# A state-space layer with a gated feed-forward layer: the mix of k as two products, the residual as turns, new orders

**Profile.** How to read it: one execution, slowest core, us unless ns; L and a number is a source line. 1 busy time by engine, 2 the same in 40 slices (tenths; PEclk the granted TensorE clock), 3 DMA queues, 4 the chain that set the end, 5 groups by cost and what they waited for, 6 DMA issues and landing times.

```text
span 973.4 us, 15457 instructions
## 1 busy us (share of the span) xinstructions
PE 897.7 (92%) x4830; PEld 695.1 (71%) x4830; DVE 906.3 (93%) x921; ACT 851.6 (87%) x2060; POOL 885.5 (91%) x392
## 2 busy tenths in 40 slices
PE   7676787999999999999999999999999999999997
PEld 4345475777877677786777688776868778788886
DVE  2799999999999999999999999999999999999765
ACT  3486888999999999998999999999999999988855
POOL 1689999999999989999999989999999998999970
PEclk9798787999999999999999999999999999999999
DMA  6426553465455626355454635556353644544320
GB/s 192 169 89 216 198 199 127 152 238 177 174 219 195 231 101 248 139 197 197 195 196 160 252 113 200 193 196 240 150 196 133 238 165 184 215 174 156 130 76 23
DMA packets 51472, 171.44 MB, mean 176 GB/s; under 512 B 5440, under 2 KB 32576, under 8 KB 35136
## 3 DMA queue, kind: packets, MB, share of 16 engines
q1 hardware_dynamic: 50576, 170.44, 47.8%
q10 hardware_dynamic: 816, 0.02, 0.0%
HBM read 153.15 MB, written 9.44 MB: 167 GB/s over the span
## 4 chain that ended last, share of the span: by engine, by line
PE 51%; ACT 26%; DVE 16%; issue 7%; DMA 0%; DVEq 0%; ACTq 0%
PE w_ps L1276 13%; PE w_ps L1283 10%; PE y_ps L1267 8%; ACT da_ps L646 8%; DVE da_ps L1018 6%; PE w_ps L1292 5%; PE w_ps L1295 5%; DVE hg L1018 4%; ACT h_tok L596 3%; DVE hg L1025 3%; PE w_ps L1360 3%; PE w_ps L1301 3%; ACT xres L850 2%; ACT h_tok L582 2%; ACT xn_tok L582 2%
## 5 line engine op out<-in xcount | busy, mean ns | idle before, releaser
L530 POOL TENSOR_TENSOR dbx<-u,b_ring 128x1024 f32<-128x1024 f32 x255 | 599.3, 2382 | 14.9 <-DVE da_ps L1018 6.4
L646 ACT ACTIVATE da_ps<-delta,a_neg 128x512 f32<-128x512 f32 x512 | 343.1, 685 | 17.4 <-DVE hg L1025 10.6
L543 POOL TENSOR_TENSOR hg<-hg,c_ring 128x1024 f32<-128x1024 f32 x123 | 292.5, 2378 | 18.1 <-ACT carry L652 17.9
L1267 PEld LDWEIGHTS y_ps<-ident,hg 128*128 128x128 f32 x2048 | 233.8, 143 | 43.9 <-issue 28.7
L1267 PE MATMUL y_ps<-ident,hg 128*128 128x128 f32 x2048 | 255.1, 276 | 10.3 <-POOL hg L543 10.3
L1018 DVE TENSOR_TENSOR_SCAN da_ps<-da_ps,carry,dbx 128x512 f32<-128x512 f32 x200 | 245.7, 1272 | 2.5 <-ACT da_ps L646 2.5
L1018 DVE TENSOR_TENSOR_SCAN hg<-da_ps,carry,dbx 128x512 f32<-128x512 f32 x184 | 224.9, 1267 | 5.8 <-ACT da_ps L646 5.4
L1025 DVE TENSOR_TENSOR hg<-da_ps,c_ring 128x1024 f32<-128x1024 f32 x132 | 160.9, 1219 | 8.4
L1018 DVE TENSOR_TENSOR_SCAN da_ps<-da_ps,dbx 128x512 f32<-128x512 f32 x64 | 75.5, 1215 | 1.9 <-ACT da_ps L646 1.7
L1018 DVE TENSOR_TENSOR_SCAN hg<-da_ps,dbx 128x512 f32<-128x512 f32 x64 | 75.3, 1210 | 2.1 <-ACT da_ps L646 1.9
L1276 PE MATMUL w_ps<-xnT,w_in 128*128 128x512 f32 x120 | 58.3, 631 | 4.8 <-DVE zs L1054 4.5
(11 more groups left out here) (194 smaller groups left out, 1339.4 us busy)
## 6 DMA issues: line engine op xcount, KB each, us to landing
c_ring<-bc_rows_dram SPq DMA_DIRECT2D x64, 1024.0 KB, 4.7
b_ring<-bc_rows_dram SPq DMA_DIRECT2D x63, 1024.0 KB, 6.3
xres<-in_L_attn_x_in_dram SPq DMA_DIRECT2D x16, 512.0 KB, 4.8
x_tok<-in_L_attn_x_in_dram SPq DMA_DIRECT2D x15, 512.0 KB, 5.9
res<-xn_tok SPq DMA_DIRECT2D x15, 512.0 KB, 3.2
out_dram<-r_out SPq DMA_DIRECT2D x15, 512.0 KB, 3.2
bc_rows_dram<-bc_rows SPq DMA_DIRECT2D x16, 64.0 KB, 6.4
w_in<-in_L_attn_W_in_dram SPq DMA_DIRECT2D x2, 256.0 KB, 4.5
```

The costliest lines, as they stand in the source:

```text
L530: pool.tensor_tensor(dbx[:, n % X_RING, :, :], u[:, ip, :, :], b.to_broadcast([P, KH, LC]), ALU.mult).then_inc(s["dbx_done"], 1)
L543: pool.tensor_tensor(part, part, c_of(n).to_broadcast([P, KH, LC]), ALU.mult).then_inc(s["g_pool"], 1)
L646: act.activation(da_of(n, h), delta[:, ip, h, :], ACT.Exp, scale=a_neg[:, h, n:n + 1]).then_inc(s["da_ready"], 1)
L1267: last = pe.matmul(y_tok[:, b, h * P:(h + 1) * P], hg[:, n % H_RING, h, b * P:(b + 1) * P], ident[:, :], is_transpose=True, start=n == 0 a ...
```

**Old kernel.**

- median of 3 runs: 975.38 us (974.22 to 981.02)
- profiled execution: 975.23 us
- its span: 973.4 us
- mean granted TensorE clock: 0.974
- TensorE busy: 897.7 us (92%), 4830 instructions
- TensorE weight loads: 695.1 us (71%)
- VectorE busy: 906.3 us (93%), 921 instructions
- ScalarE busy: 851.6 us (87%), 2060 instructions
- GpSimd busy: 885.5 us (91%), 392 instructions
- chain that ended last: PE 51%, ACT 26%, DVE 16%, issue 7%

**Reference program.**

```python
x = L0_attn_x_in                                  # (4, 2048, 256)
# attention part, on n = layernorm(x)
xz = n @ W_in;  x1, z = xz[..., :D], xz[..., D:]
proj = x1 @ W_x                                   # delta_raw, B (16), C (16)
delta = softplus(delta_raw @ W_dt + b_dt)
dA = exp(delta * A);  dBx = (delta * x1) * B      # per channel and each of 16 states
h_t = dA_t * h_(t-1) + dBx_t;  y_t = sum_states(h_t * C_t)
y = (y + x1 * D_param) * silu(z) @ W_out
res = y + n                                       # the residual is the normed input
x = x + layernorm(res) * ln_g + ln_b
# feed-forward part, on h = layernorm(x), h_prev = h shifted by one token
xr = mu_r * h + (1 - mu_r) * h_prev
xk = mu_k * h + (1 - mu_k) * h_prev
out = x + sigmoid(xr @ W_r.T) * (square(relu(xk @ W_k.T)) @ W_v.T)
```

**Patch.** The mix of k is no longer made as data: TensorE makes k as the sum of two products, mu_k * W_k with h and (1 - mu_k) * W_k with h shifted by one token. The closing chunk keeps the mix as data and loads and turns an unscaled W_k for it. The residual is no longer copied by DMA: the transposed normed input is kept for three chunks in a ring, and TensorE turns it back into the bank of wo by accumulating transposes. The normed input in tokens has one buffer in place of two. All tables of turns and banks are new; the split of the last chunk is another with as many columns.

```diff
+XN_RING = 3
-LAST_SPLIT = [0, 5, 6, 11, 12]
+LAST_SPLIT = [0, 2, 5, 6, 12]
-ACT_TURN = dict(prev=0, norm1=3, xnT1=4, xnT0=4, hT1=5, bc=6, hT0=7, sp=10, k0=11, z0=11, sum1=12, gT0=13, z1=14,
-                sq1=15, gT1=18, tanh=19, ln_exp=20, rs1=21, x0=21, x1=22, sq21=23, sq20=23, rs2=23, k1=24, square=25,
-                sum30=26, sum31=27, sum3_set=28, sq3=28, rs3=29, ev0=31, ev1=31, norm3=31)
-VEC_TURN = dict(mix1=6, mix0=8, gate=8, z0=12, z1=16, u0=20, u1=22, x21=25, x20=25, v0=31, v1=31)
-PE_TURN = dict(hT0=0, hT1=1, xnT1=1, xnT0=1, bc=1, dt0=2, dt1=2, k0=2, z0=4, z1=5, gT0=5, r0=6, r1=6, gT1=6, x1=7,
-               x0=7, wo1=7, wo0=7, k1=7, xa1=9, xa0=9, v0=12, v1=12, xo0=12, xo1=12, xD=14)
+ACT_TURN = dict(norm1=2, prev=4, hT1=4, xnT1=4, hT0=4, xnT0=4, bc=6, k0=8, sp=10, z0=11, sum1=12, z1=13, sq1=15,
+                tanh=15, gT0=18, ln_exp=19, gT1=19, rs1=21, x0=21, x1=22, sq21=23, sq20=23, rs2=23, k1=25, square=26,
+                sum30=26, sum31=28, sum3_set=28, sq3=28, rs3=29, ev0=31, ev1=31, norm3=31)
+VEC_TURN = dict(gate=10, z0=12, z1=16, u0=21, u1=22, x21=25, x20=25, v0=29, v1=31)
+PE_TURN = dict(hT0=0, xnT1=1, xnT0=1, hT1=2, dt0=2, bc=2, dt1=2, k0=2, z0=2, z1=2, r0=3, r1=3, gT0=4, x1=6, x0=6,
+               gT1=6, wo1=7, wo0=7, k1=7, xa0=8, xa1=9, v0=10, v1=11, xo0=11, xo1=12, xD=13)
...
-                sp.dma_start(res[:, :, :], xn_tok[:, par, :, :]).then_inc(s["res_set"], 16)
...
-                    act.activation(xk[:, m, 1:LC + 1], b[:, :], ACT.Copy, scale=omk[:, m:m + 1])
-                    act.activation(h_of[:, m, 1:LC + 1], b[:, :], ACT.Copy).then_inc(mixed_prev[m], 1)
+                    act.activation(h_of[:, m, 1:LC + 1], b[:, :], ACT.Copy).then_inc(read_sem(t, f"{mark}hT{m}"), 1)
...
-                def mix(m, mark, c):
-
-                    b = bank(t, f"{mark}hT{m}")
-                    need(dve, mixed_prev[m], c + 2)
-                    part = xk[:, m, 0:LC]
-                    dve.scalar_tensor_tensor(part, b[:, :], muk[:, m:m + 1], part, ALU.mult,
-                                             ALU.add).then_inc(read_sem(t, f"{mark}hT{m}"), 1)
...
+            def residual_into(out, i, v):
+
+                for b in range(2):
+                    tokens = slice((2 * v + b) * P, (2 * v + b + 1) * P)
+                    for k in range(KH):
+                        pe.matmul(by_block(out)[:, b, k * P:(k + 1) * P], xnT_of(i)[:, k, tokens], ident[:, :], is_transpose=True,
+                                  start=b == 0 and k == 0, stop=False, skip_group_check=True)
+
+            def k_by_channel(out, cols):
+
+                for k in range(KH):
+                    pe.matmul(out, w_kT[:, k, cols], h_of[:, k, 1:LC + 1], start=k == 0, stop=False)
+                for k in range(KH):
+                    last = pe.matmul(out, w_k_prev[:, k, cols], h_of[:, k, 0:LC], start=False, stop=k == KH - 1)
+                return last
...
-                        need(pe, s["res_set"], 16 * t)
-                        for b in range(2):
-                            pe.matmul(by_block(out)[:, b, :], ident[:, :], res[:, 2 * m + b, :], start=b == 0, stop=False,
-                                      skip_group_check=True)
+                        residual_into(out, t - 1, m)
...
-                        last = project(out[:, :], w_kT, xk[:, :, 0:LC], cols)
+                        last = k_by_channel(out[:, :], cols)
...
+                turn_last(w_k_bank, w_k_raw, "w_k_loaded", "w_k_turned")
+                turn_last(w_r_bank, w_r_raw, "w_r_loaded", "w_r_turned")
```

More of the change, by code:

```diff
@@ L50 @@
[L50 to L59, removed]
@@ new lines @@
+VEC_HEAD = dict(u0=10, second=14, u1=17, small=22, ffn=25)
+PE_HEAD = dict(xnT0=0, xnT1=2, dt0=3, x0=3, bc=3, x1=9, ffn=9, dt1=9, z0=12, z1=12)
+ACT_TAIL = dict(hT1=0, hT0=0, prev=0, k1=2, gT1=3, gT0=6, tanh=9, sq20=11, sq21=11, rs2=11, k0=12, square=12,
+                sum31=13, sum30=14, sum3_set=14, sq3=15, rs3=16, norm3=16, late_prev=17, ev1=18, late_hT1=19,
+                late_hT0=20, ev0=22, late_k0=24, late_k1=26, late_square=27, late_tanh=28, late_ev1=29, late_ev0=31)
+VEC_TAIL = dict(gate=3, x21=12, x20=13, v0=15, v1=17, late_v0=31, late_v1=31)
@@ L67 @@
+PE_TAIL = dict(hT0=0, hT1=1, gT0=2, k1=2, r0=3, wo0=3, gT1=3, wo1=3, k0=3, xa1=3, r1=3, xa0=4, xD=5, v0=5, v1=6,
+               xo1=7, xo0=7, late_hT1=8, late_hT0=9, late_k1=10, late_k0=11, late_r0=12, late_r1=13, late_v0=13,
+               late_v1=14, late_xo1=15, late_xo0=15)
+TAIL_BANK = dict(v1=1, gT1=0, late_r1=2, late_v0=1, late_hT1=2, r1=2, r0=0, k1=2, v0=0, hT0=1, late_v1=0, late_r0=0,
+                 gT0=1, hT1=2, wo0=1, wo1=0, late_k1=1, k0=2, late_k0=0, late_hT0=1)
 W_BANKS = 3
@@ L216, in mamba_rwkv_layer @@
         ln_rs = {ln: sem(f"ln{ln}_rs") for ln in sq}
-        mixed_prev = [sem(f"mixed_prev{m}") for m in range(KH)]
         x2_ready = [sem(f"x2_ready{v}") for v in range(2)]
@@ L329, in mamba_rwkv_layer, with xnT_of @@
         w_r_bank = work[2][:, :].rearrange("p (k n) -> p k n", k=KH)
+        w_k_raw, w_k_last = [b_ring[:, 0, KH + m:KH + m + 1, :].rearrange("p a (k n) -> p (a k) n", k=KH) for m in range(2)]
+        w_k_bank = work[1][:, :].rearrange("p (k n) -> p k n", k=KH)
+        def xnT_of(i):
+            return xnT_ring[:, i % XN_RING, :, :]
         stats = spare[:, 0, 0:6 * TB].rearrange("p (j s) -> p j s", j=TB)
@@ L485, in step @@
                         need(sp, s["dbx_done"], NS * LAST + GN * (GROUPS - 1))
+                        sp.dma_start(w_k_raw, halves(W_k)).then_inc(s["w_k_loaded"], 16)
                         sp.dma_start(w_r_raw, halves(W_r)).then_inc(s["w_r_loaded"], 16)
@@ L768, in step @@
                         if pre and at(f"xnT{m}"):
-                            from_pre(f"xnT{m}", xnT[:, m, :])
+                            from_pre(f"xnT{m}", xnT_of(t + 1)[:, m, :])
                     for mark, c in ended(t, end, late):
                         if at(mark + "prev"):
-                            for m in range(KH):
-                                need(act, mixed_prev[m], c + 1)
+                            act.wait_ge(s["before_set"], 1)
                             if mark:
                                 need_all_ready(act, t, ["k0", "k1", "r0", "r1"])
-                            act.activation(mixed[:, :, :, 0], mixed[:, :, :, LC], ACT.Copy,
+                            act.activation(h_of[:, :, 0], h_of[:, :, LC], ACT.Copy,
                                            scale=0.0 if c % CPB == 0 else 1.0).then_inc(s["prev_done"], 1)
@@ L917, in close @@
                 for m in range(KH):
-                    act.wait_ge(mixed_prev[m], NT)
-                act.activation(xk[:, :, 0], xk[:, :, LC], ACT.Copy).then_inc(s["first_share"], 1)
-                for m in range(KH):
+                    act.activation(xk[:, m, 0:1], h_of[:, m, LC:LC + 1], ACT.Copy, scale=omk[:, m:m + 1]).then_inc(s["first_share"], 1)
                     act.activation(xr[:, m, 0:1], xr[:, m, LC:LC + 1], ACT.Copy, scale=omr[:, m:m + 1]).then_inc(s["first_share"], 1)
-                act.wait_ge(s["first_share"], 1 + KH)
+                act.wait_ge(s["first_share"], 2 * KH)
                 kept(0)
@@ L926, in close @@
                 norm2(1)
+                act.wait_ge(s["w_k_turned"], 1)
+                act.activation(w_k_last, w_k_bank, ACT.Copy).then_inc(s["w_k_set"], 1)
                 norm3(0)
@@ L945, in _ @@
             dve.memset(eps[:, :], EPS).then_inc(s["flags_done"], 1)
-            for m in range(KH):
-                dve.memset(mixed[:, :, m, LC:LC + 1], 0.0).then_inc(mixed_prev[m], 1)
+            dve.memset(h_of[:, :, LC:LC + 1], 0.0).then_inc(s["before_set"], 1)
             def first_moments(c):
@@ L965, in first_norm @@
                 dve.wait_ge(ln_rs[1], c + 1)
+                if c == 1:
+                    need_all_ready(dve, -1, ["xnT0", "xnT1"])
                 for j in range(TB):
-                    last = dve.tensor_scalar(xn_tok[:, c, j, :], x_tok[:, j, :], first_mean[c][:, j, 0:1], rs[1][:, j:j + 1],
+                    last = dve.tensor_scalar(xn_tok[:, j, :], x_tok[:, j, :], first_mean[c][:, j, 0:1], rs[1][:, j:j + 1],
                                              ALU.subtract, ALU.mult)
@@ L971, in scale_ffn_weights @@
             def scale_ffn_weights():
-                for m, (w, scale) in enumerate(((w_rT, 1.0), (w_kT, 1.0), (w_vT, 0.5))):
+                for m, (w, prev, mu, om) in enumerate(((w_rT, w_r_prev, mur, omr), (w_kT, w_k_prev, muk, omk), (w_vT, None, None, None))):
                     dve.wait_ge(s["setup_pe"], 5 + m)
@@ L978, in scale_ffn_weights @@
                         dve.wait_ge(s["omu_set"], 2)
+                    if prev is not None:
                         for k in range(KH):
-                            dve.tensor_scalar(w_r_prev[:, k, :], turned[:, k, :], omr[:, k:k + 1], None, ALU.mult)
```

(39 more changed lines are left out.)

23 lines of the change are left out of this document (9 added, 14 removed).

**Outcome.** The edit cost 0.75% of the run time.

The changed kernel took 983.61 us, the median of nine runs (981.44 to 984.67), against 975.38 us of the kernel before (974.01 to 981.02). The ratio is 1.0075, with a 95% interval of 1.0054 to 1.0095: slower by 0.75%. The profiled execution took 983.61 us with a span of 981.5 us, at a mean granted clock of 0.977.

The account below looks back on a forecast made before the run. The prediction took TensorE to become the engine that sets the step, with net 2.6 us more work a step. Its terms summed as 975 + 7 (steps) + 4 (last stretch) - 1 (start) = 985 us, range 970 to 1000 us.

Parts of the forecast that it names:

- +7 us for the steps: Steady part: each step +0.2 to +0.7 us, so +3 to +9 us in 13 steps, taken as +7 us.
- -1 us for the start: Start of the kernel: its new order may give back 1 us.
- +4 us for the last stretch: Last stretch, TensorE busy 77.25 of 83.4 us: two doubled ks, about +6 us work, plus unscaled W_k turn; +4 us taken.
- The engine that sets the step: Steady step: TensorE, with net +2.6 us of work, becomes the engine that sets it; VectorE falls to about 53 us.
- the wait for the copy of the residual by DMA: Each step: the wait for the residual's copy through the DMA queue goes away; no size given.
- The work on TensorE: Each step: doubled k +3.45 us, residual 1.7 us of passes becomes 0.87 us of transposes; 53.1 us becomes 55.7 us.
- The gaps: TensorE's idle time in a steady step: 0.5 to 1 us beside 55.7 us of work, giving 56.2 to 56.7 us.
- a surprise of 970 us: Rival: VectorE set the old pace, new orders close TensorE's gaps, step 55.7 us or less, tail hides extra passes; about 970 us.

**Why the prediction was right, and in which of its terms it was not.**

The time was 983.61 us where the prediction said 985 in a range of 970 to 1000, with slower by over 1% at 0.48 and within 1% at 0.40. The measured 0.75% is in the class that it held second. The direction and the total were right. The sum was not right term by term: +7 us for the steps measured +0.2, -1 us for the start measured +4.7, and +4 us for the last stretch measured +3.2. The first two were off in opposite ways and cancelled, so that the total came within 2 us is in part luck.

**The main cause.** The change adds a net 2.6 us a step to TensorE and takes 1.5 us from VectorE and 1.3 us from ScalarE, in a step of 56.2 us that four engines share, and it reorders their work. In the steady part all this together comes out even: 56.20 us before, 56.22 us after. It is even because two effects cancel. With the old orders, the tables and banks of the kernel before, the same two changes cost 2.15 us a step (58.35 us); the new orders give back 2.13. Both sides of the exchange count. With the product of the shifted input left out, TensorE loses 3.45 us and the step falls to 55.26 us. With VectorE's 1.5 us filled again the step grows to 56.74 us, and with the scaled copies back on ScalarE, 1.3 us, to 56.88 us; of this last growth 0.4 us a step is TensorE's wait for an h that comes later. The 8 us by which the kernel is slower come from outside the steady part: 4.7 us between the start and the softplus of step 2, and 3.2 us after that of step 14. Of the 4.7 us, 1.8 us are a group of the same products at half the speed, which the change did not cause. One run of each kernel was profiled, so how often that happens to either, and what share of the 8.2 us between the medians it makes, stays open.

**The engine that sets the step: right in part.** The prediction said that TensorE becomes that engine. Taking 3.45 us from it shortened the step by 0.96 us, but adding work to VectorE alone lengthened it by 0.52 us: near 56.2 us several engines limit it together. The prediction also named, without a price, the wait for the copy of the residual by DMA as a thing that goes away. In the kernel before, neither TensorE nor ScalarE shows a wait for that copy, and the part on the residual alone brought 0.2 us a step.

**The work on TensorE: right.** The prediction priced one unit of k at 4 passes more of 0.43 us, and the new k takes 3.44 us where it took 1.72. It estimated TensorE's work in a step at 53.1 us before and 55.7 after, and said that TensorE would be left without room. It is busy 55.92 us of 56.

**The gaps: at the low end.** The prediction took 0.5 to 1 us of gaps a step, and 56.2 to 56.7 us. Measured is 56.22, so about 0.5 us of gaps. It charged +7 us for 13 steps, and the 12 steps measured gave +0.2. Part of that is a reading of the step before as 56.0 us where it is 56.20; the rest is that the new orders close nearly all of the gaps. This is their work alone: with both parts of the change and the old orders the step is 58.35 us and the kernel takes 1007.5 us, 3.2% slower than before. The prediction named the orders only as the way to a surprise of 970 us. It should have priced them: gaps of 2 us and more a step stayed with TensorE where work was added and the order was kept. In the chain of waits of that kernel the added k lies between ScalarE's instructions, which explains the gaps; no run put it elsewhere alone.

**The start: wrong sign.** The prediction took 1 us off for the new order. The start, up to the softplus of step 2, became 4.7 us longer. Of this, 2.0 us were in the first 58 us, and 1.8 us of them in one group of products at half the speed, which the last section shows. The other 2.7 us came between the softplus of step 0 and that of step 2. These are TensorE's timelines at step 2, before and then after the change:

```profile
155.81 1.94 PE L1301 MATMUL w_ps<-ident,xn_tok 128*128 128x128 f32 x8 [2.88 <-ACT xn_tok L582]
```

```profile
159.60 1.94 PE L1303 MATMUL w_ps<-ident,xn_tok 128*128 128x128 f32 x8 [3.35 <-ACT xn_tok L581]
...
165.09 1.99 PE L1296 MATMUL w_ps<-mixed,w_kT 128*128 128x512 f32 x4
...
168.63 3.60 PE L1262 MATMUL w_ps<-xnT_ring,w_dtx 128*128 128x512 f32 x8
```

From the softplus of step 0 to the transposes of the normed input in step 2, ahead of the first k, it is 97.58 us before and 99.42 after. With both parts of the change and the old orders it is 97.60. So the new orders, made for full steps, cost 1.8 us in steps 0 and 1. The remaining 0.9 us are in step 2 itself, where the new orders put the first doubled k ahead of the products of dt that the softplus waits for; with the shifted product left out, the stretch from the one softplus to the other is 1.3 us shorter.

**The last stretch: right in sign and near in size, the working less so.** The prediction took +4 us for "two doubled ks", about 6 us of work, and the turn of the unscaled W_k; measured is +3.2. After the softplus of step 14 the changed kernel runs five doubled units of k, which is 8.6 us more work. Leaving the shifted product out of them shortens the stretch by 4.6 us, to 130.24 us, so about half of this work counts. In the changed kernel's chain of waits TensorE has about 121 of the last 134.8 us, and about 87 of 131.6 before. Here too the orders are in the result: with the old ones the stretch takes 138.0 us.

**The two parts of the change** are of opposite value. The residual by turns alone, with the old orders, took 971.6 us, 0.46% faster than before (0.9954, interval 0.9934 to 0.9973); it takes work from TensorE and adds none elsewhere. The part on k alone, with the old orders, took 1015.4 us, 4.0% slower, with a step of 58.84 us. How the residual by turns would do with an order made for it was not tried.

**What to carry to other kernels.**

When all engines are busy for about 95% or more of a step, price an exchange between them on both sides, and do not expect the sum of busy times to be the answer: moving the mix of k to TensorE cost 2.6 us a step with the order kept, though it freed 2.8 us on two other engines. The only part that gained by itself was the one where one engine loses work and none gets any. Work added to an engine that runs its queue in order costs its place as well as its length: the same two changes took 1007.5 us with the old order and 983.6 us with a new one, and that new order took 1047.2 us once k had to wait for a mix again, in part because TensorE's clock fell after such waits. So order and content are to be timed together, and an order made for full steps is to be looked at again in the first and last ones.

**What the runs showed of the hardware.**

**VectorE and GpSimd.** Operations of VectorE with both tensors in SBUF were held while GpSimd worked, 8 of 30 for 4 to 5.3 us. In the run with such operations, VectorE's timeline and then GpSimd's (start us, length us):

```profile
469.26 6.01 DVE L1099 SCALAR_TENSOR_TENSOR mixed<-w_k_prev,muk,w_kT 128x512 f32<-128x512 f32 x1
...
478.69 0.72 DVE L1099 SCALAR_TENSOR_TENSOR mixed<-w_k_prev,muk,w_kT 128x512 f32<-128x512 f32 x1
```

```profile
467.74 2.38 POOL L543 TENSOR_TENSOR hg<-hg,c_ring 128x1024 f32<-128x1024 f32 x1
470.05 4.68 POOL L530 TENSOR_TENSOR dbx<-u,b_ring 128x1024 f32<-128x1024 f32 x2
478.94 2.68 POOL L530 TENSOR_TENSOR dbx<-u,b_ring 128x1024 f32<-128x1024 f32 x1 [4.22 <-DVE hg L1019]
```

The operation that started at 469.26 ended at 475.27, 0.54 us after the last of three GpSimd instructions in a row, at 474.73. So it waited not for one of them but until GpSimd had a gap, and the gap came when GpSimd had to wait for a scan of VectorE (4.22 us, the last row). The one at 478.69, which began with GpSimd idle, took 0.72 us, and the GpSimd instruction that began beside it took 2.68 us, where they take 2.39 on average. The same operation with one tensor in PSUM took 0.745 us on average with GpSimd as busy. By the Trainium skill, "SBUF — State Buffer", section "Who interferes with whom", a VectorE instruction with two SBUF inputs contends with a GpSimd instruction that reads SBUF, and one with at most one SBUF input, outside the 2-port modes, does not. The trace agrees with both (6.01 and 0.745 us).

**Float32 on TensorE.** A product over 512 columns is two recorded instructions of 0.43 us, 0.86 us together; a transpose of 128 columns is one of 0.109 us, half of what a product costs for as many columns (0.215 us). By the Trainium skill, "FP8 and Floating Point Precision", section "TensorE Precision Notes", true float32 takes four passes through the array. The trace fits this in the total: at 2.4 GHz 0.86 us are 2,064 cycles, 4.03 for each of 512 columns. It records two instructions and not four, so the passes themselves are not seen.

**The clock at the start.** The same eight passes of 256 columns, at the same place of both kernels, in TensorE's timeline before and then after the change:

```profile
10.80 1.99 PE L1236 MATMUL w_ps<-c_ring 128*128 128x256 f32 x8 [0.69 <-ACT c_ring L620]
```

```profile
10.79 3.78 PE L1222 MATMUL w_ps<-c_ring 128*128 128x256 f32 x8 [0.69 <-ACT c_ring L619]
```

Nothing ahead of them on TensorE had changed, and they took 1.8 us more, at half the speed, 0.45 us in place of 0.23 for a pass of 256 columns. That is the ratio of TensorE's two clocks, 1.2 and 2.4 GHz. The granted clock of the profile does not show it: it is 1.00 in both, as these busy times from 11 to 12 us say, before and then after the change (6 instructions against 3):

```profile
11.00:12.00 1.00, 1.00 (x6) 0.87 (x6) 0.68 (x3) 0.95 (x3) 0.00 (x0) 1.00 1.06 332
```

```profile
11.00:12.00 1.00, 1.00 (x3) 0.82 (x4) 0.69 (x3) 0.95 (x3) 0.00 (x0) 1.00 1.08 343
```

So the durations suggest a clock that had not risen yet, and no run proves it. In the run with VectorE's time filled again, whose code is the same up to there, these passes took 1.99 us and the softplus of step 0 started at 57.84 us, not 60.18. So some 2 us of a run's time hang on how fast these first products run, and not on the change.

**The clock after a wait.** Where the mix was put back under the new orders, TensorE idled for 4.59 us before k, and in the 10 us from 472 us its granted clock was 0.61 and 0.71 in place of 1.00; a pass of 512 columns took 0.90 us there, and 0.43 us at the full clock.
